# Clearing semaphores in parts, one fetch per group of output planes, and routing a sixth group inside the second attention

## The edit

Every stage's `clear` takes a part of the semaphores. TensorE clears none at its start any more: SyncE clears them in parts spread over its stream in the three later stages, and in the closing block five engines clear a fifth each. `ROUTED` goes from 5 to 6, so the last stage routes two groups (6 and 7) and the second attention six; the statistics of the last group are finished earlier in `drain`. A token's two plane rows now lie beside each other in DRAM, and one DMA fetches both for a group (8 fetches in place of 16). GpSimd joins three groups and VectorE five, four of these at fixed steps of the last jobs; the stores follow all fetches, in another order.

```diff
-ROUTED = 5
+ROUTED = 6
...
-    def clear(self, eng):
-        for s in self.sems:
+    def clear(self, eng, part=0, parts=1):
+
+        for s in self.sems[part::parts]:
             eng.sem_clear(s)
...
-            earlier.clear(pe)                      (in each of the three later stages)
...
+                if g:
+                    earlier.clear(sp, g - 1, GROUPS - 1)       (experts)
...
+                earlier.clear(sp, p - 4, UNITS // 2 - 4)       (attention1)
...
+                if tile(k):
+                    earlier.clear(sp, k - FIRST, TILES)        (sorted_experts)
...
-        BY_POOL = 4
-        spare = [under_slots[:, s * W:(s + 1) * W].rearrange("p (n u f) -> p n u f", n=2, f=C) for s in range(2 * WS)]
-        parts_of = [p[:, :, :, 0:C] for p in pay] + spare[0:GROUPS - PAY]
+        BY_POOL = 3
+        SUMS_AT = ((JOBS, 2), (JOBS + 1, 0), (JOBS + 1, 1), (JOBS + 1, 2))
+        spare = [under_slots[:, s * W:(s + 1) * W] for s in range(2 * WS)]
+        payload = [p.rearrange("p n u f -> p (n u f)")[:, 0:W] for p in pay]
+        parts_of = [t.rearrange("p (u f) -> p u f", u=GROUP) for t in payload + spare[0:GROUPS - PAY]]
...
-            def fetch(i):
-                for n in range(2):
-                    first = n * B * N + group_of(i) * COLS
-                    sp.dma_start(parts_of[i][:, n, :, :],
-                                 planes[first:first + COLS, :].rearrange("(u p) f -> p u f", p=P)
-                                 ).then_inc(fetched[i], 16)
+            of_token = planes[0:2 * B * N, :].rearrange("(g u p n) f -> g p u (n f)", n=2, g=GROUPS, p=P)
...
             for i in range(GROUPS):
-                fetch(i)
-                if i >= 4:
-                    store(i - 4)
-            for i in range(4, GROUPS):
+                sp.dma_start(parts_of[i], of_token[group_of(i)]).then_inc(fetched[i], 16)
+            for i in (0, 3, 1, 4, 5, 2, 6, 7):
                 store(i)
...
                 x_part(0)
+                norms.scalar(act, last_part, norm_asked, norm_rooted)
                 weights.scalar(act, 1, 3)
...
-                norms.scalar(act, last_part, norm_asked, norm_rooted)
                 twin(1)
...
-                twin(2)
                 hidden(4)
                 weights.scalar(act, 5, 7)
-                sigmoid(2)
...
                 products(4)
-                router(2)
                 products(5)
-                positions(2)
                 products(6)
                 products(7)
-                earlier.clear(pe)
...
                 x_part(0)
+                norms.vector(dve, stats, last_part, norm_steps, [0], norm_asked, norm_rooted, norm_ready)
+                dve.wait_ge(norm_ready, 1)
                 normalise(1)
...
-                norms.vector(dve, stats, last_part, norm_steps, [0], norm_asked, norm_rooted, norm_ready)
                 low(2)
                 weights.rest(dve, 3, 5, False)
                 logits(1)
-                dve.wait_ge(norm_ready, 1)
                 normalise(2)
...
-                logits(2)
-                choose(2, 1)
-                choose(2, 2)
                 low(5)
-                take_positions(2)
                 dve.tensor_tensor(seen[:, :], seen[:, :].bitcast(F32), in_group[:, :], ALU.add).then_inc(totalled, 1)
-                place(2)
...
-                if k == JOBS + 1 and c == 1:
-                    join(BY_POOL)
+                if (k, c) in SUMS_AT:
+                    join(BY_POOL + SUMS_AT.index((k, c)))
...
-            for i in range(BY_POOL + 1, GROUPS):
+            for i in range(BY_POOL + len(SUMS_AT), GROUPS):
                 join(i)
...
             @block.sync
             def _(sp):
-                earlier.clear(sp)
+                earlier.clear(sp, 0, 5)
...                                           (scalar 1, vector 2, gpsimd 3, tensor 4, each of 5)
-    d["ids"] = np.arange(1, 2 * B * N + 1, dtype=np.float32).reshape(2, UNITS, P).transpose(2, 0, 1)
+    d["ids"] = np.arange(1, 2 * B * N + 1, dtype=np.float32).reshape(UNITS, P, 2).transpose(1, 2, 0)
```

More of the change, by code:

```diff
@@ L862, in _ @@
                         sp.dma_start(coming.raw[:, i % 2, :], coming.jobs[i][2]).then_inc(c_landed[i % 2], 16)
+                if g:
+                    earlier.clear(sp, g - 1, GROUPS - 1)
         @block.gpsimd
@@ L1372, in _ @@
                 context(p)
+                earlier.clear(sp, p - 4, UNITS // 2 - 4)
         @block.gpsimd
@@ L2249, in step @@
                                  ).then_inc(xg_in[t % 2], 16)
+                if tile(k):
+                    earlier.clear(sp, k - FIRST, TILES)
                 if MOVED <= k + 2 < AFTER:
@@ L2323, in _ @@
                 tiles = x[:, group_of(i) * GROUP:(group_of(i) + 1) * GROUP, :]
-                pool.wait_ge(fetched[i], 32)
+                pool.wait_ge(fetched[i], 16)
                 pool.wait_ge(out_done.sem, out_done.at(job_of(i) + 1))
                 for n in range(2):
-                    pool.tensor_tensor(tiles, tiles, parts_of[i][:, n, :, :], ALU.add).then_inc(pool_summed.sem, 1)
+                    pool.tensor_tensor(tiles, tiles, parts_of[i][:, :, n * C:(n + 1) * C], ALU.add).then_inc(pool_summed.sem, 1)
                     if n == 0:
@@ L2697, in join @@
                 tiles = x[:, group_of(i) * GROUP:(group_of(i) + 1) * GROUP, :]
-                dve.wait_ge(fetched[i], 32)
+                dve.wait_ge(fetched[i], 16)
                 dve.wait_ge(out_done.sem, out_done.at(job_of(i) + 1))
                 for n in range(2):
-                    dve.tensor_tensor(tiles, tiles, parts_of[i][:, n, :, :], ALU.add).then_inc(summed.sem, 1)
+                    dve.tensor_tensor(tiles, tiles, parts_of[i][:, :, n * C:(n + 1) * C], ALU.add).then_inc(summed.sem, 1)
                     if n == 0:
@@ L2769, in _ @@
             def _(sp):
-                earlier.clear(sp)
+                earlier.clear(sp, 0, 5)
+            @block.scalar
+            def _(act):
+                earlier.clear(act, 1, 5)
+            @block.vector
+            def _(dve):
+                earlier.clear(dve, 2, 5)
+            @block.gpsimd
+            def _(pool):
+                earlier.clear(pool, 3, 5)
+            @block.tensor
+            def _(pe):
+                earlier.clear(pe, 4, 5)
         earlier.replace([], ExitStack())
```

## What the kernel has to compute

```python
x = x + _L0_xattn_ref(_layernorm(x), ctx_2048, ...)
x = x + _L0_ffn_ref(_layernorm(x), ...)
x = x + _L1_xattn_ref(_layernorm(x), ctx_2048, ...)
x = x + _L1_ffn_ref(_layernorm(x), ...)

def _L1_ffn_ref(hidden_states, ...):
    normed = hidden_states * rsqrt(mean(square(hidden_states)) + 1e-08) * norm_weight
    shared = relu(normed @ sw1 + sb1) @ sw2 + sb2
    probs = sigmoid(flat @ router_w.T)
    scores, idx = top_k(probs, 2)
    w = scores / (sum(scores) + 1e-06)
    h = relu(einsum('td,edh->teh', flat, ew1) + eb1)
    eo = einsum('teh,eho->teo', h, ew2) + eb2
    return shared + einsum('teo,te->to', eo, comb)      # comb holds w at idx
```

## Where the time went without the edit

| | |
|---|---|
| median of 3 runs | 1401.2 us |
| the profiled execution | 1400.35 us |
| its span in the trace | 1398.6 us |
| TensorE busy | 1244.5 us (89%) |
| VectorE busy | 1053.7 us (75%) |
| ScalarE busy | 890.1 us (64%) |
| GpSimd busy | 703.0 us (50%) |
| mean granted TensorE clock | 0.958 |

### One profiled run, no edit

The page is one execution under the profiler, slowest core; times in us unless marked ns, Lnnn a source line. Parts: engine busy times, 40 slices in busy tenths (PEclk is TensorE's granted clock), DMA queues, the critical chain, the costliest instruction groups (busy, mean ns, idle before and its releaser), DMA issues. The chain is left out here.

```text
span 1398.6 us, 35965 instructions
## 1 busy us (share of the span) xinstructions
PE 1244.5 (89%) x13401; PEld 1035.3 (74%) x13401; DVE 1053.7 (75%) x2077; ACT 890.1 (64%) x1681; POOL 703.0 (50%) x733
## 2 busy tenths in 40 slices
PE   4999999589999999999699999999999745899995
PEld 3777777468777777778589888898898634788884
DVE  5888888457867777876536677889899867787886
ACT  3888888565656666555355556565665445788884
POOL 2555533036667656656432333656666437066664
PEclk9999999789999999999899999999999966899998
DMA  5334222023133223213110000000000023147726
GB/s 175 116 114 137 100 89 96 2 84 97 53 101 84 68 77 91 61 53 98 45 40 10 11 16 10 9 18 22 18 21 14 17 81 120 50 155 241 257 97 186
DMA packets 88373, 109.64 MB, mean 78 GB/s; under 512 B 13322, under 2 KB 55050, under 8 KB 88202
## 3 DMA queue, kind: packets, MB, share of 16 engines
q1 hardware_dynamic: 83210, 97.05, 22.1%
q0 software_dynamic: 4992, 10.30, 2.2%
HBM read 61.70 MB, written 29.82 MB: 65 GB/s over the span
## 5 line engine op out<-in xcount | busy, mean ns | idle before, releaser
L893 POOL TENSOR_TENSOR b_h_lo<-b_h,b_h_hi 128x512 fp32r<-128x512 f32 x168 | 216.8, 1296 | 177.3 <-ACT b_h_hi L915 176.2
L915 ACT ACTIVATE b_h_hi<-b_h 128x512 fp32r<-128x512 f32 x168 | 105.2, 626 | 74.6 <-DVE b_h L1116 74.2
L910 ACT ACTIVATE b_zg<-b_zg 128x512 f32<-128x512 f32 x168 | 97.6, 581 | 78.6 <-PE b_zg L955 78.4
L1116 DVE TENSOR_TENSOR b_h<-b_zg,b_uw 128x512 f32<-128x512 f32 x168 | 116.2, 692 | 33.7 <-ACT b_zg L910 21.7
L2319 POOL DMA_INDIRECT planes_dram<-d_y_out,d_back x92 | 96.6, 1050 | 82.1 <-DVE d_y_out L2725 60.8
L1109 DVE TENSOR_TENSOR b_uw<-b_zu,b_gw 128x512 f32<-128x512 f32 x128 | 88.1, 688 | 55.1 <-PE b_zu L955 47.2
L2651 DVE TENSOR_TENSOR d_h_lo<-d_h,d_h_hi 128x512 fp32r<-128x512 f32 x124 | 90.8, 735 | 35.1 <-ACT d_h_hi L2364 31.6
L367 POOL TENSOR_TENSOR a_qx<-a_qT,headmask 128x256 f32<-128x256 f32 x64 | 38.0, 614 | 116.0 <-ACT a_qT L402 116.0
L574 DVE TENSOR_REDUCE a_top<-a_score_ps 128x8 f32<-128x1024 f32 x64 | 78.1, 1220 | 18.7 <-PE a_score_ps L465 18.7
L1398 POOL TENSOR_TENSOR c_prob<-c_prob,c_recip 128x512 f32<-128x512 f32 x64 | 65.5, 1045 | 49.7 <-DVE c_recip L1810 49.7
L1817 DVE TENSOR_TENSOR c_oT_lo<-c_oy,c_oT_hi 128x512 fp32r<-128x512 f32 x64 | 43.7, 683 | 48.2 <-ACT c_oT_hi L1526 47.9
(11 more groups left out here) (394 smaller groups left out, 4190.1 us busy)
## 6 DMA issues: line engine op xcount, KB each, us to landing
rows_dram<-a_blank SPq DMA_DIRECT2D x32, 520.0 KB, 3.3
b_gw<-gates_dram SPq DMA_DIRECT2D x64, 256.0 KB, 3.7
d_up_slot<-d_up_tab SPq DMA_DIRECT2D x15, 512.0 KB
d_down_slot<-d_down_tab SPq DMA_DIRECT2D x15, 512.0 KB, 3.6
d_xg<-rows_dram SPq DMA_DIRECT2D x23, 260.0 KB
b_gm<-gates_dram SPq DMA_DIRECT2D x32, 160.0 KB, 3.3
c_craw<-in_c_ctxT_dram SPq DMA_DIRECT2D x16, 256.0 KB, 3.0
a_raw_w<-in_b_w_dram SPq DMA_DIRECT2D x6, 448.0 KB, 4.1
```

What stands on the lines that cost most here:

```text
L893: pool.tensor_tensor(h_lo[:, m % HS, :], h[:, m % HF, :], h_hi[:, m % HS, :].bitcast(F32), ALU.subtract).then_inc(lo_done.sem, 1)
L910: act.activation(zg_ps[:, n % ZG, :], zg_ps[:, n % ZG, :], ACT.Silu).then_inc(sg_done.sem, 1)
L915: act.activation(h_hi[:, m % HS, :], h[:, m % HF, :], ACT.Copy).then_inc(hi_done.sem, 1)
L1116: dve.tensor_tensor(h[:, n % HF, :], zg_ps[:, n % ZG, :], uw[:, n % 2, :], ALU.mult).then_inc(h_done.sem, 1)
```

## Timing with the edit

The kernel needs nearly the same time, 0.22% more.

The kernel after the change takes 1404.6 us (median of 13 runs, 1402.78 to 1405.62), beside 1401.2 us for the kernel before (13 runs, 1399.39 to 1403.14) on the same chips. The ratio is 1.0022 with a 95% interval of 1.0014 to 1.0031: about 3 us slower. 1387 us was forecast, with a range of 1379 to 1395. Where two kernels of this document are compared in per cent, it is by their ratios to the kernel before, which was timed beside each of them; its median moved by up to 1.1 us between sittings.

What follows compares the result with a forecast made beforehand. TensorE, busy 89% of the span, was taken to bound the kernel through its steady stages, with the change acting only at their seams; -7 -3 -5 +5 -4 = -14 us gave 1387 us, range 1379 to 1395.

Steps and rivals of the forecast that it cites:

- The step that failed: Second attention: group 4's scatter fills GpSimd's idle hole, landing about 1139 us; the sixth group costs 5 us.
- The last stage's drain: Before the last stage's tiles: 7 us gained from TensorE's clearing and 5 us from one routed group fewer.
- the clearing: Seam before the last stage's tiles: taking semaphore clearing off TensorE gains all 7 us of its idle time.
- One routed group fewer: Last stage's drain: 10 us less choosing, placing and scattering, counted as a 5 us gain.
- that scatter chain: Last stage's drain: first tile waits for GpSimd's last scatter; this chain would bound next once the clearing is gone.
- The seam before the experts: Start of the dense experts: clearing lies inside an 8.3 us gap, of which 3 us are gained.
- The closing block: End of the kernel: five engines sharing the clearing, instead of SyncE alone, save 4 us.
- The joins: Closing part: the rearranged joins gain nothing; moved earlier, they only fill VectorE's idle time.
- The other side: Second attention: group 5's routing stretches it by 20 us, dense experts gain nothing; 1405 us, slower at chance 0.03.

## Looking back

### Why the prediction was wrong

**The main cause: the sixth group's routing made the second attention 19.0 us longer, and the last stage gave back only 9.2 us, the gain of the clearing included.** (Groups are numbered from 0, so the sixth is group 5.) The tail of the second attention, from its last transpose of x to the last stage's first transpose, takes 80.7 us in the kernel before and 99.7 us in the kernel after; the drain behind it, to the first tile's transpose, 50.6 and 41.4 us. With the rest of the change kept and five groups routed in the second attention again, the tail took 80.6 us and the kernel 1395.09 us, 0.61% less than the whole change. With the sixth group moved alone the tail took 101.1 us and the kernel 1416.35 us.

**The step that failed** is the one which said that group 4's scatter fills a hole of GpSimd from 1126.6 us on, lands at about 1139 us, and that the sixth group costs 5 us. It cost 19.0 us, and the scatter landed by 1152.2 us. The hole was real (GpSimd was idle until 1140.35 us), but it was read on the engine alone, without what the new work would put ahead of the scatter in the same stream. Its start was also 2 us early: in the kernel before ScalarE filled group 4's payload until 1128.56 us, in a row that the prediction did not read:

```profile
1125.37 3.19 ACT L1560 ACTIVATE route_pay<-x_resid,c_r_shift,c_r_rstd 128x128 f32<-128x128 f32 x8 [1.47 <-DMA rows_dram<-route_pay,route_dest]
```

Three things were missed. The first and the third are each shown by a run; the second is seen in traces only:

- The scatter stood behind the comparison of group 5 (of each expert's probability with the others', to find the top two). It was ready at 1133.65 us, when ScalarE had filled the payload, and was issued from 1140.68 us, because the comparison ahead of it in GpSimd's stream waited 10.85 us, until 1139.91 us, for VectorE's probabilities; VectorE had first waited 2.86 us for TensorE and then worked through the statistics of 28 units. With six of the eight DMAs ahead of the comparison, the kernel took 1397.88 us instead of 1404.6 us (by the ratios 5.7 us) and the tail 4.6 us less. The Trainium skill, in "PSUM — Partial Sum Buffer", section "Engine vs sequencer instructions", says that the queues of ScalarE, VectorE and GpSimd are strict FIFO; the trace agrees, with the 7.0 us that the ready scatter stood there.
- One payload buffer chains everything: group 3's scatter, the filling of group 4 (3.2 us), its eight scatters (1.26 us apart), their landing, the filling of group 5, and the stage's end. The prediction had the links from the eight scatters on and assumed that the first two were in time. Group 4's filling began at 1130.47 us after 4.28 us of waiting for group 3's scatter. With a buffer of its own for group 4, besides the new order, both waits of ScalarE were gone and the tail took another 2.8 us less; the total (1396.44 us) did not separate them.
- Group 5's four products on GpSimd (of its tokens with the router's weights, 2.4 us each) and four reductions on VectorE (1.2 us each) were not priced at all. The products stand ahead of group 3's last scatters. With both left out the kernel took 1400.22 us (by the ratios 3.9 us less), the tail 6.1 us less, and group 4 was placed 6.3 us earlier. With the new order and the second buffer in place, leaving them out took 3.4 us off the tail.

With all three taken away the kernel took 1394.31 us, 0.71% or 9.9 us less than the whole change. The tail still took 88.9 us, 8.2 us over the kernel before. VectorE's small steps of group 5 (probabilities, rank, mask, positions, picking, placing) fill about 5 us in its last 9 us, and ScalarE loads two activation tables (1.28 us each) around the sixth group's exponential; these 8.2 us were not divided further.

**The last stage's drain was counted at -12 us and gave -9.2 us.** Of these, 7 us were to come from the clearing, on the ground that ScalarE and VectorE stand still with TensorE; but GpSimd did not, and the first tile waits for its last scatter. In the prediction's order, clearing first, the kernel with five groups routed early shows that the clearing alone gave nothing (50.6 to 51.3 us): the 7.0 us gap vanished, and an 8.3 us wait for the rows, whose last scatter was issued at 1187.6 us as before, took its place. One routed group fewer then gave 9.9 us (51.3 to 41.4), not 5. In the other order the group gave 4.9 us (50.6 to 45.7) and the clearing 4.3 us, with 3.4 us left as a wait for the first tile's rows. The prediction had named that scatter chain as the next bound and still took the clearing's 7 us in full.

**The seam before the experts** was counted at -3 us: the stage's first transpose came at 274.6 and 273.8 us in the two kernels that clear on TensorE, and between 271.2 and 272.7 us in the six that do not, about 2 us earlier. **The closing block** was counted at -4 us: from VectorE's last join to the span's end the kernels with five engines clearing take 4.6 to 4.8 us, those with SyncE alone 7.6 and 8.5 us; right, at 3 to 4 us. **The joins** were counted at nothing, and the stretch from the last tile's transpose to the last join is 55.0 us against 54.6 us; right as well.

**The other side**, 1405 us, was given a chance of 0.03. It said that group 5's routing, queued behind group 4's scatters and sharing VectorE and GpSimd with the last units, would stretch the second attention by 20 us. The stretch and its place are right (19.0 us). The queue is right for the payload buffer only; in GpSimd's stream it was the other way round, group 4's scatters behind group 5's comparison. That its total met 1404.6 us is in part luck: it kept 12 us for the drain (9.2 measured) and nothing for the experts (about 2). Where group 4's scatter stands in GpSimd's stream could be read in the source beforehand.

### What to carry to other kernels

Idle time of an engine is a hole for new work only from where that work stands in the engine's in-order stream: list what will stand ahead of it and what each of those waits for, above all for a DMA out of a buffer that the next round has to refill. When work is moved to an earlier stage whose tail is a chain of small dependent steps, price the whole chain there (19.0 us here), not the work's busy time, and price what is given back in the later stage from what bounds that stage next. Two savings on parallel chains that meet at one wait are not added: take the longer chain that is left.

### What was not expected of the hardware

- Half as many fetches, each with 1024 contiguous bytes of a token instead of two of 512, showed no gain at the first join. GpSimd's first join waited 5.30 us for its fetch before and 5.36 us after, and began 35.9 and 36.0 us after the last tile's transpose (1372.33 - 1336.4, 1377.82 - 1341.8), though the span's packets fell from 88373 to 84150. No run isolated the fetches.
- The tiles' stretch got 1.6 to 3.5 us shorter in every kernel that does not clear on TensorE (140.5 to 142.2 us against 143.8 and 144.0 us). In the 10 us after the first tile's transpose TensorE has 18 matmuls in the kernel before and 27 in the kernel after, and its one wait for the tile's low part is 4.3 us against 2.4 us. No run isolated this.
- Clearing on TensorE cost more than the idle time it shows. In the 5.5 us behind the 7.0 us gap of the kernel before the granted clock was 0.51, the lower of its two levels (1.2 GHz), and matmuls started 0.43 us apart; with the gap gone (five groups routed early) the same matmuls started 0.23 us apart at a granted clock of 1.00. So the wait that replaced the gap is longer than it (8.3 us).
- The products cost VectorE more than their reductions. While one of group 5's products ran on GpSimd (1102.82 to 1105.20 us), a VectorE step over 128x16 elements, 0.23 us in the median, took 2.19 us and ended at 1105.23 us. With the products left out, and in the kernel before, no VectorE step took so long at that place. Steps of the same line took up to 2.24 us elsewhere in every kernel.
